# The Mish product in two halves, with the clamp and two compares between them

## Chip, cores and metric

One core of one Trainium2 chip runs the kernel. The metric is the device time of one execution, in microseconds (us); less is better. TensorE is the matrix engine (PE in the rows, its weight loads PEld), VectorE is DVE, ScalarE is ACT, GpSimd is POOL, SyncE is SP.

## What is computed

The reference is one layer of graph attention over 12,500 nodes and 200,000 edges, the edges sorted by receiver, followed by a residual sum and a layer norm. Cut to what matters:

```python
sent = nodes[senders] @ Wi + bi          # 256 columns: 8 heads of 32
recv = nodes[receivers] @ Wj + bj
x = mish(sent + recv)                    # x * tanh(softplus(x))
logits = einsum('ehk,k->eh', x, a_w) + a_b
unnorm = exp(logits - segment_max(logits, receivers)[receivers])
weights = unnorm / segment_sum(unnorm, receivers)[receivers]
out = segment_sum(sent * weights[:, :, None], receivers)
return layernorm(nodes + out)
```

The kernel computes Mish of z as a product. With e = exp(z), clamped from above at 1e9, and r = exp(-ln((1 + e)^2 + 1)), which is 1 / ((1 + e)^2 + 1), it is mish(z) = -2 (r - 0.5) z. The factor -2 lies in the score weights.

## The kernel before

**Stages.** First it projects all nodes block by block and stores `sent_rows` and `received_rows` in device memory. Then the edge stage takes nearly all of the time. It walks over 107 windows of up to 15 tiles of 128 edges. A window has four groups of tiles, `g` = 0 to 3, of 4, 4, 4 and 3 tiles (`width`). Group g holds the tiles g, g + 4, g + 8, and so on. Tiles lie side by side along the free dimension, so a group is up to 512 edges wide, and the 256 features are two halves (`hf`) of 128 partitions. So `z_ps`, `e_buf` and `h_buf` have the shape [128, 2 parities, 2 halves, 512], and one instruction over both halves has 1024 columns (768 in group 3).

**Slots.** Each engine runs its own instruction stream, in the order in which the code is written; semaphores tie the streams together. On each engine `slot(i, g)` is one step of a software pipeline; `behind(i, g, lag)` gives the window and group that lie `lag` slots behind (a negative lag: ahead). `Window.count` turns a position into the value of a semaphore. Buffers alternate by the parity of g, or by window modulo 4 (`BUFS`).

**One group's way:**

- GpSimd gathers the group's sent rows, one indirect DMA a tile (L658). It needs the buffer freed by the scatter of four windows before (`out_done`).
- TensorE makes z in PSUM (`z_ps`): transposes of the gathered rows (L889) and two matmuls that add the received rows (L892), first for half 0, then for half 1. It needs z's buffer free: `h_done` of the group two before, since the Mish product of that group reads the same parity.
- ScalarE: Exp of z into `e_buf` (L744, `exp_done`). VectorE: clamp (L1139, `cut_done`). ScalarE: Square of e + 1 (L780), Ln (L789), and in its next slot Exp(-x) (L739, `r_done`), which gives r.
- VectorE, in its next slot: the product `mish` (L1112) into `h_buf`, `h_done`.
- TensorE, two slots on: the scores (L904), `score_done`, into `lt_ps`. Later VectorE's scans find each node's maximum, ScalarE takes the Exp, VectorE multiplies the messages (L1120), and TensorE scatters them: it multiplies them by the selection matrix `sel` and adds into `acc_ps` (L951, `out_done`).
- The selection matrix of the window after: VectorE compares (L1171), one of 128x128 a tile, `sel_done`; TensorE transposes them (L925) and ScalarE copies them out (L750).

**VectorE's order in a slot** is written by hand: the product of the group before (`mish`); in slot 0 two Newton steps of the layer norm (L1081, L1086); the clamp; in slot 1 denominators; in slot 2 statistics, messages and two scans (L1160, L1161); the four compares (three in slot 3); in slot 3 a scan; then messages where they didn't go before, and in slot 3 index columns, a scan and a difference (L1208 to L1218). The compares of slot g are for group g of the next window.

**ScalarE's order** is L739 (group before), L744, L750, small copies, L780, L789.

Of the kernel before, what the change touches and what calls it, by code (L numbers as in the profile page):

```python
# [8 lines left out]
ALU = mybir.AluOpType  # L9
# [6 lines left out]
TILES = 15  # L16
GROUPS = 4
WIDE = 4
BUFS = 4
# [8 lines left out]
E_MAX = 1.0e9  # L28
# [52 lines left out]
def behind(i, g, lag):  # L81

    s = g - lag
    return i.shift(s // GROUPS), s % GROUPS


def width(g):

    return len(range(g, TILES, GROUPS))


def gnn_program(nc, x, src, dst, wi, bi, wj, bj, aw, ab, out):
# [22 lines left out]
    with ctx:  # L115
        def sb(name, shape, dt=F32):
            return ctx.enter_context(nc.sbuf_tensor(name, shape, dt))

        def sem(name):
            return ctx.enter_context(nc.semaphore(name))  # L120
# [3 lines left out]
        node_col = sb("node_col", [P, P])  # L124
# [34 lines left out]
        dl = sb("dl", [P, BUFS, TILES])  # L159
        s_buf = sb("s_buf", [P, BUFS, TILES, ROW])  # L160
        r_buf = sb("r_buf", [P, BUFS, 2, D], F32R)
        sel = sb("sel", [P, BUFS, TILES, P])
        selT = sb("selT", [P, 2, WIDE * P], F32R)
        e_buf = sb("e_buf", [P, 2, 2, WIDE * P])
        h_buf = sb("h_buf", [P, 2, 2, WIDE * P])
# [71 lines left out]
        z_ps = ctx.enter_context(nc.psum_tensor("z_ps", [P, 2, 2, WIDE * P], F32))  # L237
# [58 lines left out]
        dl_done = sem("dl_done")  # L296
# [5 lines left out]
        exp_done = sem("exp_done")  # L302
        cut_done = sem("cut_done")
# [3 lines left out]
        h_done = sem("h_done")  # L307
# [10 lines left out]
        out_done = sem("out_done")  # L318
# [511 lines left out]
        def _(pe):  # L830
# [3 lines left out]
            for c in range(0, edge_tiles, 512):  # L834
                m = min(512, edge_tiles - c)
                last = pe.matmul(pm[:, c // 512, 0:m], ones_row[0:1, :], firsts[0:1, c:c + m],
                                 start=True, stop=True)
# [34 lines left out]
            def blocks_path():  # L872

                def slot(i, g):

                    par = g % 2

                    if i.exists:
                        k, n = i.buf, width(g)
                        pe.wait_ge(selT_done, i.count(GROUPS, g + 1))  # L880
                        if g == 0:
                            pe.wait_ge(r_in[k], i.uses(16))
                        pe.wait_ge(gathered[k][g], i.uses(16 * n))
                        if i.positive(GROUPS, g - 1):
                            pe.wait_ge(h_done, i.count(GROUPS, g - 1))
                        for hf in range(2):
                            f = slice(hf * P, (hf + 1) * P)
                            for t in range(n):
                                pe.matmul(z_ps[:, par, hf, t * P:(t + 1) * P], s_buf[:, k, g + GROUPS * t, f],  # L889
                                          ident[:, :], is_transpose=True, start=t == 0, stop=False)  # L890
                            for part in range(2):
                                last = pe.matmul(z_ps[:, par, hf, 0:n * P], r_buf[:, k, part, f], selT[:, par, 0:n * P],  # L892
                                                 start=False, stop=part == 1)
                        last.then_inc(z_done, 1)

                    j, h = behind(i, g, 2)
                    if j.exists:
                        pe.wait_ge(h_done, j.count(GROUPS, h + 1))
                        if h == 0:
                            pe.wait_ge(lt_done, j.count(1, 4))  # L900
                        for hf in range(2):
                            for t in range(width(h)):
                                at_end = h == max(v for v in range(GROUPS) if t < width(v))
                                last = pe.matmul(lt_ps[32 * t:32 * t + 32, :], score_w[:, h, hf, :],  # L904
                                                 h_buf[:, par, hf, t * P:(t + 1) * P],
                                                 start=h == 0 and hf == 0, stop=at_end and hf == 1,
                                                 tile_position=(0, 32 * t))
                        last.then_inc(score_done, 1)
# [10 lines left out]
                    j, h = behind(i, g, -2)  # L919
                    if j.exists:  # L920
# [3 lines left out]
                        for t in range(width(h)):  # L924
                            last = pe.transpose(selT_ps[:, t * P:(t + 1) * P], sel[:, j.buf, h + GROUPS * t, :],  # L925
                                                ident[:, :])
# [18 lines left out]
                    j, h = behind(i, g, 10)  # L945
                    if j.exists:
# [3 lines left out]
                        for t in range(h, TILES, GROUPS):  # L950
                            last = pe.matmul(acc_ps, sel[:, j.buf, t, :], s_buf[:, j.buf, t, :],  # L951
                                             start=t == 0, stop=h == GROUPS - 1 and t + GROUPS >= TILES)
                        last.then_inc(out_done, 1)

                def body(i):
                    for g in range(GROUPS):
                        slot(i, g)
# [26 lines left out]
        def _(dve):  # L984
# [98 lines left out]
            def refine_b(before):  # L1083

                dve.wait_ge(newton, before * 4 + 1)
                dve.tensor_tensor(nt[:, 1:2], nt[:, 0:1], rs0[:, :], ALU.mult).then_inc(newton, 1)  # L1086
# [16 lines left out]

            def blocks_path():

                def mish(j, h, par):

                    w = width(h) * P
                    if j.positive(GROUPS, h - 1):
                        dve.wait_ge(score_done, j.count(GROUPS, h - 1))  # L1110
                    dve.wait_ge(r_done, j.count(GROUPS, h + 1))
                    dve.scalar_tensor_tensor(h_buf[:, par, :, 0:w], e_buf[:, par, :, 0:w], 0.5, z_ps[:, par, :, 0:w],  # L1112
                                             ALU.subtract, ALU.mult).then_inc(h_done, 1)

                def messages(j, h):

# [6 lines left out]
                def slot(i, g):  # L1123

                    par, cols = g % 2, width(g) * P
                    before, third, fourth, coming = i.shift(-1), i.shift(-3), i.shift(-4), i.shift(3)

                    j, h = behind(i, g, 1)
                    if j.exists:
                        mish(j, h, 1 - par)  # L1130

                    if g == 0 and fourth.exists:
                        refine_a(fourth.count(1))
                    if g == 0 and fourth.exists:
                        refine_b(fourth.count(1))

                    if i.exists:
                        dve.wait_ge(exp_done, i.count(GROUPS, g + 1))
                        dve.tensor_scalar(e_buf[:, par, :, 0:cols], e_buf[:, par, :, 0:cols], E_MAX, None,  # L1139
                                          ALU.min).then_inc(cut_done, 1)  # L1140

                    if g == 1 and third.exists:
                        dve.wait_ge(out_done, third.count(GROUPS, GROUPS))
# [10 lines left out]
                    j, h = behind(i, g, 8)  # L1154
# [8 lines left out]

                    j, h = behind(i, g, -4)
                    if j.exists:
                        old = j.shift(-BUFS)
                        dve.wait_ge(dl_done, j.count(1, 1))
                        if old.exists:
                            dve.wait_ge(out_done, old.count(GROUPS, h + 1))
                        for t in range(h, TILES, GROUPS):  # L1170
                            last = dve.tensor_scalar(sel[:, j.buf, t, :], node_col[:, :], dl[:, j.buf, t:t + 1], None,  # L1171
                                                     ALU.is_equal)
                        last.then_inc(sel_done, 1)

                    if g == 3 and before.exists:
# [12 lines left out]
                    j, h = behind(i, g, 8)  # L1188
# [192 lines left out]
```

## Time and profile before

| | |
|---|---|
| median of 3 runs | 2434.49 us (2433.11 to 2437.27) |
| profiled execution | 2435.07 us, span 2433.3 us |
| granted TensorE clock | 0.987 over the span, 1.00 in the edge stage |
| TensorE busy | 2318.4 us (95%) |
| VectorE busy | 2107.7 us (87%) |
| ScalarE busy | 2029.1 us (83%) |
| GpSimd busy | 1717.2 us (71%) |
| instructions | 59390 |

A row of a group gives line, engine, operation, output<-input, shape and count; then the busy time in us and the mean duration in ns; then the idle time of the engine just before these instructions, in us, with what ended it. Idle time that is put down to "issue" is time for which the profile shows no releaser. A row of the timeline gives the start, the duration, the engine and the line; xN means that N instructions are merged in it, and square brackets hold the idle time before it. Times in the timeline count from the start of the span. A row of the view by windows gives the stretch, its length, the busy us of TensorE, its weight loads, VectorE, ScalarE and GpSimd with their instruction counts, the granted clock as a share, the DMA share and GB/s.

### The profile page before, as it was taken

To read this page: it belongs to the slowest core of one execution; us is meant where nothing else is said; L and a number is where in the kernel's file an instruction comes from. 1 tells how busy PE (TensorE), PEld (TensorE's weight loads), DVE (VectorE), ACT (ScalarE), POOL (GpSimd) and SP (SyncE) were. 2 spreads that over 40 slices of the span, in tenths; PEclk is the share of its full clock that TensorE was granted. 3 is DMA by queue.
4 is the path that set the end of the run, shared out by engine and by line. 5 is a ranking of instruction groups with operands and counts; after the bars stand their busy time and mean duration, and the time that the engine had idled before them with its cause. 6 is when DMAs were issued, how large, how long until landed. Compare 5 with 4: busy or idle time off the path is not lost.

```text
span 2433.3 us, 59390 instructions
## 1 busy us (share of the span) xinstructions
PE 2318.4 (95%) x17807; PEld 1753.9 (72%) x17807; DVE 2107.7 (87%) x5175; ACT 2029.1 (83%) x2980; POOL 1717.2 (71%) x1829
## 2 busy tenths in 40 slices
PE   3997799999999999999999999999999999999997
PEld 2775577777777777777777777777777777777775
DVE  4776589988899989998999888889998999899987
ACT  1333899999999999999999999999999999999994
POOL 3555777777777777777777777777777777777770
PEclk8998899999999999999999999999999999999999
DMA  6787444444444444444444444444444444444440
GB/s 188 271 290 247 131 128 130 130 129 128 128 127 125 123 126 125 125 122 126 124 125 123 126 124 124 124 125 125 124 124 125 126 124 124 125 126 124 135 119 20
DMA packets 167463, 329.27 MB, mean 135 GB/s; under 512 B 46332, under 2 KB 92002, under 8 KB 167379
## 3 DMA queue, kind: packets, MB, share of 16 engines
q0 software_dynamic: 90208, 252.28, 34.8%
q1 hardware_dynamic: 77202, 76.35, 10.7%
q8 instruction: 26, 0.43, 0.1%
q14 instruction: 27, 0.21, 0.0%
HBM read 273.42 MB, written 56.64 MB: 136 GB/s over the span
## 4 chain that ended last, share of the span: by engine, by line
ACT 42%; DVE 29%; issue 19%; PE 6%; DMA 2%; DVEq 1%; POOL 1%; POOLq 0%; SPq 0%; ACTq 0%
ACT e_buf L780 14%; ACT e_buf L789 14%; ACT e_buf L739 14%; DVE e_buf L1139 11%; DVE h_buf L1112 4%; DVE s_buf L1120 4%; PE z_ps L849 3%; DVE sel L1171 2%; DVE fwd L1177 2%; DVE top L1212 2%; DMA received_rows<-rhl 1%; PE pm L951 1%; DVE nt L1081 1%; DVE dl L1208 1%; DMA xt<-in_x_dram 1%
## 5 line engine op out<-in xcount | busy, mean ns | idle before, releaser
L658 POOL DMA_INDIRECT s_buf<-sent_rows,src_i x1605 | 1597.5, 995 | 548.9 <-issue 500.1
L951 PE MATMUL pm<-s_buf,sel 128*128 128x264 f32 x3210 | 795.1, 390 | 2.1 <-DVE y L1182 2.1
L1112 DVE SCALAR_TENSOR_TENSOR h_buf<-e_buf,z_ps 128x1024 f32<-128x1024 f32 (+1 forms) x428 | 494.1, 1155 | 224.1 <-ACT e_buf L739 217.3
L951 PEld LDWEIGHTS pm<-s_buf,sel 128*128 128x128 f32 x3210 | 583.8, 192 | 80.3 <-issue 3.1
L892 PE MATMUL z_ps<-selT,r_buf 128*128 128x512 f32 (+1 forms) x1712 | 586.4, 424 | 0.0
L780 ACT ACTIVATE e_buf<-e_buf 128x1024 f32<-128x1024 f32 (+1 forms) x428 | 430.7, 1006 | 180.2 <-DVE e_buf L1139 180.2
L889 PE MATMUL z_ps<-ident,s_buf 128*128 128x128 f32 x3210 | 500.7, 276 | 37.5 <-DVE h_buf L1112 17.4
L889 PEld LDWEIGHTS z_ps<-ident,s_buf 128*128 128x128 f32 x3210 | 386.4, 141 | 194.8 <-ACT selT L750 75.3
L1120 DVE TENSOR_TENSOR s_buf<-s_buf,pm 128x1024 f32<-128x1024 f32 (+1 forms) x428 | 486.8, 1137 | 0.2 <-ACT s_buf L769 0.2
L739 ACT ACTIVATE e_buf<-e_buf 128x1024 f32<-128x1024 f32 (+1 forms) x428 | 429.8, 1004 | 13.6
L789 ACT ACTIVATE e_buf<-e_buf 128x1024 f32<-128x1024 f32 (+1 forms) x428 | 430.6, 1006 | 10.3
L744 ACT ACTIVATE e_buf<-z_ps 128x1024 f32<-128x1024 f32 (+1 forms) x428 | 407.9, 953 | 4.5 <-PE z_ps L892 4.5
L1171 DVE TENSOR_SCALAR sel<-node_col,dl 128x128 f32<-128x128 f32 x1605 | 356.6, 295 | 0.0
L1139 DVE TENSOR_SCALAR e_buf<-e_buf 128x1024 f32<-128x1024 f32 (+1 forms) x428 | 283.8, 663 | 7.8 <-ACT e_buf L744 7.8
L904 PE MATMUL pm<-h_buf,score_w 128*32 128x128 f32 x6420 | 275.5, 279 | 0.0
L925 PE MATMUL pm<-ident,sel 128*128 128x128 f32 x1605 | 270.3, 288 | 0.8 <-ACT selT L750 0.8
L904 PEld LDWEIGHTS pm<-h_buf,score_w 128*32 128x32 f32 x6420 | 160.4, 109 | 143.8 <-issue 143.4
L892 PEld LDWEIGHTS z_ps<-selT,r_buf 128*128 128x128 f32 x1712 | 260.6, 192 | 0.0
L750 ACT ACTIVATE selT<-pm 128x512 fp32r<-128x512 f32 (+1 forms) x428 | 240.8, 563 | 2.2 <-PE pm L925 2.1
L925 PEld LDWEIGHTS pm<-ident,sel 128*128 128x128 f32 x1605 | 168.4, 141 | 69.4 <-issue 63.7
L849 PE MATMUL z_ps<-w_part,xT_part 128*128 128x512 f32 x588 | 165.8, 420 | 17.7 <-DVE xT_part L1050 17.5
L849 PEld LDWEIGHTS z_ps<-w_part,xT_part 128*128 128x128 f32 x588 | 106.5, 195 | 43.6 <-DVE xT_part L1050 22.1
(108 smaller groups left out, 1510.0 us busy)
## 6 DMA issues: line engine op xcount, KB each, us to landing
r_buf<-received_rows SPq DMA_DIRECT2D x107, 256.0 KB, 2.8
s_buf<-sent_rows,src_i POOLq DMA_INDIRECT x1605
received_rows<-rhl POOLq DMA_DIRECT2D x98, 256.0 KB, 3.3
x_buf<-in_x_dram SPq DMA_DIRECT2D x106, 128.0 KB, 2.1
out_dram<-y_buf SPq DMA_DIRECT2D x106, 128.0 KB
sent_rows<-sr POOLq DMA_DIRECT2D x98, 128.0 KB, 3.1
xt<-in_x_dram SPq DMA_DIRECT2D x97, 128.0 KB, 3.5
sel<-dst_padded POOLq DMA_DIRECT2D x3, 781.5 KB, 6.0
```

Of the source, the lines that this page charges most:

```text
L658: pool.indirect_dma_start(out=s_buf[:, k, t, 0:D], out_offset=None, in_=s_dram, in_offset=bass.IndirectOffsetOnAxis(ap=src_i[:, k, t:t + 1 ...
L739: act.activation(e_buf[:, 1 - par, :, 0:w], e_buf[:, 1 - par, :, 0:w], ACT.Exp, scale=-1.0).then_inc(r_done, 1)
L780: act.activation(e_buf[:, par, :, 0:cols], e_buf[:, par, :, 0:cols], ACT.Square, bias=1.0).then_inc(sq_done, 1)
L789: act.activation(e_buf[:, par, :, 0:cols], e_buf[:, par, :, 0:cols], ACT.Ln, bias=1.0).then_inc(ln_done, 1)
L889: pe.matmul(z_ps[:, par, hf, t * P:(t + 1) * P], s_buf[:, k, g + GROUPS * t, f], ident[:, :], is_transpose=True, start=t == 0, stop=False)
L892: last = pe.matmul(z_ps[:, par, hf, 0:n * P], r_buf[:, k, part, f], selT[:, par, 0:n * P], start=False, stop=part == 1)
L904: last = pe.matmul(lt_ps[32 * t:32 * t + 32, :], score_w[:, h, hf, :], h_buf[:, par, hf, t * P:(t + 1) * P], start=h == 0 and hf == 0, sto ...
L925: last = pe.transpose(selT_ps[:, t * P:(t + 1) * P], sel[:, j.buf, h + GROUPS * t, :], ident[:, :])
L951: last = pe.matmul(acc_ps, sel[:, j.buf, t, :], s_buf[:, j.buf, t, :], start=t == 0, stop=h == GROUPS - 1 and t + GROUPS >= TILES)
L1112: dve.scalar_tensor_tensor(h_buf[:, par, :, 0:w], e_buf[:, par, :, 0:w], 0.5, z_ps[:, par, :, 0:w], ALU.subtract, ALU.mult).then_inc(h_don ...
L1120: dve.tensor_tensor(sent, sent, weights[:, :, :, None].broadcast_to([P, width(h), HEADS, HD]), ALU.mult).then_inc(msg_done, 1)
L1139: dve.tensor_scalar(e_buf[:, par, :, 0:cols], e_buf[:, par, :, 0:cols], E_MAX, None, ALU.min).then_inc(cut_done, 1)
```

## The change

VectorE's product of a group becomes two instructions, one per half of the features, each of which raises `h_done`; the semaphore now counts two a group. Between the two stand, in this order, the first two compares of the slot (tiles g and g + 4) with their waits, and the clamp. The other compares (two, in slot 3 one) stay in their place. The Newton steps `refine_a` and `refine_b` come behind the second half. On TensorE the wait for z's buffer is split: before half 0 of z it asks for the first half of the product, before half 1 for the second. The scores wait for both.

```diff
--- before.py
+++ after.py
@@ -881,9 +881,9 @@
                         if g == 0:
                             pe.wait_ge(r_in[k], i.uses(16))
                         pe.wait_ge(gathered[k][g], i.uses(16 * n))
-                        if i.positive(GROUPS, g - 1):
-                            pe.wait_ge(h_done, i.count(GROUPS, g - 1))
                         for hf in range(2):
+                            if i.positive(2 * GROUPS, 2 * (g - 2) + hf + 1):
+                                pe.wait_ge(h_done, i.count(2 * GROUPS, 2 * (g - 2) + hf + 1))
                             f = slice(hf * P, (hf + 1) * P)
                             for t in range(n):
                                 pe.matmul(z_ps[:, par, hf, t * P:(t + 1) * P], s_buf[:, k, g + GROUPS * t, f],
@@ -895,7 +895,7 @@
 
                     j, h = behind(i, g, 2)
                     if j.exists:
-                        pe.wait_ge(h_done, j.count(GROUPS, h + 1))
+                        pe.wait_ge(h_done, j.count(2 * GROUPS, 2 * h + 2))
                         if h == 0:
                             pe.wait_ge(lt_done, j.count(1, 4))
                         for hf in range(2):
@@ -1103,14 +1103,18 @@
 
             def blocks_path():
 
-                def mish(j, h, par):
+                def mish(j, h, par, hf):
 
                     w = width(h) * P
-                    if j.positive(GROUPS, h - 1):
+                    if hf == 0 and j.positive(GROUPS, h - 1):
                         dve.wait_ge(score_done, j.count(GROUPS, h - 1))
                     dve.wait_ge(r_done, j.count(GROUPS, h + 1))
-                    dve.scalar_tensor_tensor(h_buf[:, par, :, 0:w], e_buf[:, par, :, 0:w], 0.5, z_ps[:, par, :, 0:w],
+                    dve.scalar_tensor_tensor(h_buf[:, par, hf, 0:w], e_buf[:, par, hf, 0:w], 0.5, z_ps[:, par, hf, 0:w],
                                              ALU.subtract, ALU.mult).then_inc(h_done, 1)
+
+                def compare(j, t):
+
+                    return dve.tensor_scalar(sel[:, j.buf, t, :], node_col[:, :], dl[:, j.buf, t:t + 1], None, ALU.is_equal)
 
                 def messages(j, h):
 
@@ -1127,17 +1131,30 @@
 
                     j, h = behind(i, g, 1)
                     if j.exists:
-                        mish(j, h, 1 - par)
+                        mish(j, h, 1 - par, 0)
+
+                    j, h = behind(i, g, -4)
+                    if j.exists:
+                        old = j.shift(-BUFS)
+                        dve.wait_ge(dl_done, j.count(1, 1))
+                        if old.exists:
+                            dve.wait_ge(out_done, old.count(GROUPS, h + 1))
+                        compare(j, h)
+                        compare(j, h + GROUPS)
+
+                    if i.exists:
+                        dve.wait_ge(exp_done, i.count(GROUPS, g + 1))
+                        dve.tensor_scalar(e_buf[:, par, :, 0:cols], e_buf[:, par, :, 0:cols], E_MAX, None,
+                                          ALU.min).then_inc(cut_done, 1)
+
+                    j, h = behind(i, g, 1)
+                    if j.exists:
+                        mish(j, h, 1 - par, 1)
 
                     if g == 0 and fourth.exists:
                         refine_a(fourth.count(1))
                     if g == 0 and fourth.exists:
                         refine_b(fourth.count(1))
-
-                    if i.exists:
-                        dve.wait_ge(exp_done, i.count(GROUPS, g + 1))
-                        dve.tensor_scalar(e_buf[:, par, :, 0:cols], e_buf[:, par, :, 0:cols], E_MAX, None,
-                                          ALU.min).then_inc(cut_done, 1)
 
                     if g == 1 and third.exists:
                         dve.wait_ge(out_done, third.count(GROUPS, GROUPS))
@@ -1163,13 +1180,8 @@
 
                     j, h = behind(i, g, -4)
                     if j.exists:
-                        old = j.shift(-BUFS)
-                        dve.wait_ge(dl_done, j.count(1, 1))
-                        if old.exists:
-                            dve.wait_ge(out_done, old.count(GROUPS, h + 1))
-                        for t in range(h, TILES, GROUPS):
-                            last = dve.tensor_scalar(sel[:, j.buf, t, :], node_col[:, :], dl[:, j.buf, t:t + 1], None,
-                                                     ALU.is_equal)
+                        for t in range(h + 2 * GROUPS, TILES, GROUPS):
+                            last = compare(j, t)
                         last.then_inc(sel_done, 1)
 
                     if g == 3 and before.exists:
```

## Rows read from the trace of the kernel before

**Rows 1.** Page: chain by engine. Windows: a steady stretch, busy time per engine.

```profile
ACT 42%; DVE 29%; issue 19%; PE 6%; DMA 2%; DVEq 1%; POOL 1%; POOLq 0%; SPq 0%; ACTq 0%
...
1000.00:1400.00 400.00, 394.25 (x3161) 298.12 (x3160) 360.48 (x893) 362.02 (x516) 296.19 (x299) 1.00 0.43 125
```

**Rows 2.** Groups: three by shape, 600 to 2300 us; then Square, whole run (page).

```profile
L658 POOL DMA_INDIRECT s_buf<-sent_rows,src_i x1268 | 1263.8, 997 | 437.0 <-issue 403.1 <-PE pm L951 34.0
...
L1112 DVE SCALAR_TENSOR_TENSOR h_buf<-e_buf,z_ps 128x1024 f32<-128x1024 f32 x254 | 310.2, 1221 | 154.0 <-ACT e_buf L739 153.0 <-PE pm L904 1.0
...
L1112 DVE SCALAR_TENSOR_TENSOR h_buf<-e_buf,z_ps 128x768 f32<-128x768 f32 x84 | 80.2, 955 | 7.7 <-ACT e_buf L739 5.0
...
L780 ACT ACTIVATE e_buf<-e_buf 128x1024 f32<-128x1024 f32 (+1 forms) x428 | 430.7, 1006 | 180.2 <-DVE e_buf L1139 180.2
```

**Rows 3.** Timeline, slot 2: start us, us, engine line operation [idle before it].

```profile
1505.04 1.06 ACT L739 ACTIVATE e_buf<-e_buf 128x1024 f32<-128x1024 f32 x1
...
1506.01 1.01 ACT L744 ACTIVATE e_buf<-z_ps 128x1024 f32<-128x1024 f32 x1
1506.20 1.22 DVE L1112 SCALAR_TENSOR_TENSOR h_buf<-e_buf,z_ps 128x1024 f32<-128x1024 f32 x1 [0.51 <-ACT e_buf L739]
...
1507.34 0.69 DVE L1139 TENSOR_SCALAR e_buf<-e_buf 128x1024 f32<-128x1024 f32 x1
...
1508.06 1.06 ACT L780 ACTIVATE e_buf<-e_buf 128x1024 f32<-128x1024 f32 x1 [0.56 <-DVE e_buf L1139]
...
1510.24 1.06 ACT L739 ACTIVATE e_buf<-e_buf 128x1024 f32<-128x1024 f32 x1
```

**Rows 4.** Timeline: the end of slot 3, and slot 0.

```profile
1514.89 0.84 ACT L739 ACTIVATE e_buf<-e_buf 128x768 f32<-128x768 f32 x1
...
1515.50 0.29 DVE L1218 TENSOR_TENSOR diff<-logit,top 128x128 f32<-128x128 f32 x1
...
1515.84 0.95 DVE L1112 SCALAR_TENSOR_TENSOR h_buf<-e_buf,z_ps 128x768 f32<-128x768 f32 x1
...
1517.00 0.69 DVE L1139 TENSOR_SCALAR e_buf<-e_buf 128x1024 f32<-128x1024 f32 x1
...
1517.67 0.89 DVE L1171 TENSOR_SCALAR sel<-node_col,dl 128x128 f32<-128x128 f32 x4
...
1518.45 0.15 DVE L1096 TENSOR_TENSOR rs<-nt,rs 128x1 f32<-128x1 f32 x1
```

**Rows 5.** Timeline of TensorE: z of groups 3, 0, 1; then the Exp.

```profile
1507.54 0.31 PEld L889 LDWEIGHTS z_ps<-ident,s_buf 128*128 128x128 f32 x3 [0.52 <-issue]
...
1508.11 0.42 PEld L889 LDWEIGHTS z_ps<-ident,s_buf 128*128 128x128 f32 x3
...
1512.75 0.42 PEld L889 LDWEIGHTS z_ps<-ident,s_buf 128*128 128x128 f32 x4 [0.48 <-ACT selT L750]
...
1519.53 0.71 PE L892 MATMUL z_ps<-selT,r_buf 128*128 128x512 f32 x2
...
1520.87 1.01 ACT L744 ACTIVATE e_buf<-z_ps 128x1024 f32<-128x1024 f32 x1
```

**Rows 6.** Timeline of GpSimd's gathers, with VectorE's compares and TensorE's scatters.

```profile
1507.00 1.14 POOL L658 DMA_INDIRECT s_buf<-sent_rows,src_i  x1 [0.30 <-issue]
...
1509.70 0.95 POOL L658 DMA_INDIRECT s_buf<-sent_rows,src_i  x1 [0.30 <-issue]
...
1510.05 0.91 DVE L1171 TENSOR_SCALAR sel<-node_col,dl 128x128 f32<-128x128 f32 x4
...
1707.10 1.95 PE L951 MATMUL pm<-s_buf,sel 128*128 128x264 f32 x8
...
1709.85 0.94 POOL L658 DMA_INDIRECT s_buf<-sent_rows,src_i  x1 [0.62 <-issue]
...
1732.61 2.03 PE L951 MATMUL pm<-s_buf,sel 128*128 128x264 f32 x8
...
1737.43 0.94 POOL L658 DMA_INDIRECT s_buf<-sent_rows,src_i  x1 [0.97 <-issue]
```

## Prediction before the run

> **What bounds the kernel now.** I read the page's table and its chain that ended last first. The chain is ScalarE 42%, VectorE 29%, "issue" 19%, TensorE only 6%, although TensorE is busy 98.6% of a steady stretch [rows 1]. A matmul's busy time overlaps its neighbours', so the chain counts for more: the bound is a loop between ScalarE and VectorE, once per slot. Then I read the groups by shape: a window has 15 gathers, and 1268 gathers in 1700 us are 84.5 windows, so a window takes 20.11 us, or four slots of about 5 us [rows 2]. Last I read the timeline of one slot. The last Exp (L739) starts at 1505.04, the Mish product (L1112) at 1506.20, the clamp (L1139) at 1507.34, Square (L780) at 1508.06, and the next L739, after Square and Ln, at 1510.24: one round of 5.20 us. ScalarE stands idle for 0.56 us ahead of Square, for want of the clamp [rows 3]; over the run that idle time is 180.2 us [rows 2]. VectorE has 154.0 us of idle time ahead of the full-width product in the steady stretch [rows 2]. So the time from L739 to the clamp is paid in full. The clamp itself also needs the first Exp (L744), which runs 1506.01 to 1507.02.
>
> **The change, part by part.**
>
> *One product becomes two halves.* A product of 1024 columns takes 1221 ns, one of 768 takes 955 ns [rows 2]: 266 ns for 256 columns, so 1.04 ns a column and 157 ns fixed. A half of 512 should take 0.69 us. The next VectorE instruction starts 0.08 us before a product's end (1506.20 + 1.22 - 1507.34 [rows 3]), so a half holds the queue for 0.61 us, two for 1.22 instead of 1.14: +0.08 us of VectorE a slot. No row shows a half alone. Its bounds are 0.57 us (half of 1.14, no fixed cost) and 0.77 us (0.61 and the whole 157 ns paid again); I take 0.61, since the two shapes give the line directly. The Trainium skill (Perfetto Trace Analysis, Optimizing Scalar/DVE Operations) gives some 125 ns of engine time fixed for VectorE on PSUM. By it a half would hold (1.14 - 0.125) / 2 + 0.125 = 0.63 us, an estimate; 0.02 us a slot are 8 us over the run, taken from the 65 below, which stays above the cap that I come to. The rows go before it.
>
> *Two compares ahead of the clamp.* Four compares start at 1517.67 and the next instruction at 1518.45: 0.195 us each, two are 0.39 [rows 4]. They are moved, not added.
>
> *The clamp's new start, in full slots.* From the product's start: 0.61 + 0.39 = 1.00 us instead of 1.14, a gain of 0.14. The other condition is L744. The product starts 0.10 us behind L739's end, and L744 ends 0.92 behind it, so the clamp could start 1.02 behind that end and will at 1.10 [rows 3]. The compares thus lie almost wholly in time that the clamp would have waited anyway. Bounds: by 0.57 the gain stops at 0.22 (L744); by 0.77 it is -0.02.
>
> *Slots 1 and 2* gain 0.14 each. *Slots 3 and 0* go together. In slot 3 VectorE has a long row of small instructions. Its last (L1218) starts at 1515.50 and takes 0.29, and the next product starts at 1515.84, 0.11 behind L739's end at 1515.73 [rows 4]. With the usual overlap VectorE could have started it at about 1515.71: 0.13 us of slack. It now comes 0.08 later, L739 0.14 earlier, so the product gains only 0.05. In slot 0 the Newton steps (L1081, L1086) stood between product and clamp: 1.16 us from 1515.84 to 1517.00. The half of 384 columns holds 0.48, compares 0.39, so 0.87: 0.29 gained, and L744 (ready 1.02 behind L739's end, so 0.39 earlier than the clamp's old start) allows it. Together 0.34. The Newton steps move behind the second half; y is stored later, hidden by the 1 us for which VectorE is idle ahead of slot 1. The sum is 0.14 + 0.14 + 0.34 = 0.62 us a window. With 105 of 107 windows (the first and last fill and drain) that is 65 us.
>
> *What comes later.* The second half ends after the clamp, at 1.00 + 0.61 + 0.69 = 2.30 us from the first one's start instead of 1.22. Behind it are queued the Newton steps, the denominators, messages and the other compares; messages and compares are wanted two slots on. The one who waits is TensorE, which needs the second half's PSUM columns for the z of two groups on. Its two new waits are placed per half, so the first half of z may start earlier and the second starts later. In slot 3 the first half now starts at 1507.54, 0.12 behind the product's end, and the second at 1508.11 [rows 5]. The second would now be allowed at 1506.20 + 2.30 + 0.12 = 1508.62: half a us later. It comes back, for there is a wait of 0.48 before z of group 0 at 1512.75 [rows 5]. But the slack further on is small: z of group 1 ends at 1520.24, and its Exp (L744) starts at 1520.87 [rows 5].
>
> So a second loop has to be added up, once round a window: from z of group 1 ready, Exp to clamp 0.10 + 1.12, clamp 0.72, Square 1.09, Ln 1.09, L739 to product 1.16, half 0.61, compares 0.39, clamp 0.61, second half and signal 0.81, then TensorE from the second half of z(3) to the end of z(1): 1520.24 - 1508.11 - 0.48 of wait = 11.65. The sum is 19.35 us. It lies under 20.11 - 0.62 = 19.49, by only 0.14.
>
> *GpSimd's gathers.* Fifteen gathers a window come at a pitch of 1.25 us or more. Over the steady stretch GpSimd's idle time is 437.0 us, of which 1268 x 0.30 = 380 come with every issue; 57 us are left [rows 2]. A 0.97 us gap every fourth window (0.67 over the rest, 21 times, 14 us) is not a wait: the scatter before it had long ended [rows 6]. The other 43 us are waits for a freed buffer: such a gather starts 0.80 us behind the end of the scatter (L951), as 1709.85 behind 1709.05 [rows 6]. So GpSimd has only 43 / 1700 = 2.5% to give: it can't do a window in less than 20.11 x 0.975 = 19.61 us. That is above the 19.49 that the first loop would allow. The change doesn't touch a gather, and so the gain is capped at 0.50 us a window, 53 us in all.
>
> What can raise this floor is the clamp: a gather that spans it took 1.14 us, one that spans four compares 0.95 [rows 6]. The Trainium skill (SBUF — State Buffer, SBUF: two separate sides) says that VectorE's two-port operations lock GpSimd out while it writes descriptors, which speaks against compares joined to the clamp. By it a gather could be held through 1.00 us instead of 0.61. In the rows the compares alone hold none, so the sum adds nothing.
>
> **Sum.** The loops reach 65 us, GpSimd stops them at 53. TensorE, which then waits for a gather here and there and has under 1% of slack, should cost some of it again; I take 7 us, from bounds of 0 and the 20 us that 0.2 us a window would be. The profiled execution took 2435.07 us (span 2433.3), 0.6 over the median of 2434.49. 2435.1 - 53 + 7 = 2389.
>
> **The rivals.**
>
> 1. *The loop's gain comes in full:* GpSimd's waits are longer than I counted, or gathers collide less with the clamp. 2435 - 65 = 2370, down to 2363 if a half costs 0.57. For it: the issue gap of 0.30 may hide waiting. Against: gathers without a wait show the same 0.30. Chance 0.22.
>
> 2. *TensorE takes part of it:* its second halves wait in more slots than slot 3, and half the 0.50 us is lost: 2400 to 2428. For it: 98.6% busy. Chance 0.15.
>
> 3. *Nothing moves:* a half costs 0.75 us or more, or the gathers get longer by 0.5 us a window, 0.12 in each slot, because compares and clamp stand in one run of 1.00 us: 0.5 x 105 = 53 us, which cancels the gain. Then 2430 to 2439. The second is the rule on two-port operations that the Trainium skill's SBUF page states. Against it are the line through two shapes and the gather over compares. Chance 0.08, of which 0.04 for the gathers.
>
> 4. *Slower:* the second loop, through TensorE. Its place is the second half of z waiting for the late half of the product; it decides when its 19.35 grows past 20.11, that is by 0.76 us a window. An extra stall of 0.4 us in z of groups 0 and 1 each would do: TensorE, held in the middle of z, can't load weights ahead. Each further 0.1 us costs 10 us; with 1.0 us of stalls, 20.35 a window, 2460. For it: the late release, 1.08 us after the old one. Against: TensorE has 1.0 us of visible waits a window before z, and the late half falls into them in three slots. Chance 0.13.
>
> **How the numbers follow.** The forecast (2380 to 2400, the GpSimd floor binds) has 0.42. Rival 1 has 0.22, rival 2 0.15, rival 3 0.08, rival 4 0.13. The likeliest is 2389. The range 2366 to 2433 holds the forecast, nearly all of rival 1, rival 2 and a part of 3. A measurement of this kernel can tell about 0.2% (5 us) from no change. Faster by over 0.2%: 0.42 + 0.22 + 0.15, less a little, and a part of rival 3: 0.80. Within 0.2%: 0.07. Slower: 0.13.
>
> **What would show it.** After: products of about 690 and 556 ns, 856 of them; the clamp 1.00 us behind the first half's start and still not behind L744; ScalarE's idle time before Square down from 180 us to about 120; a window in 19.6 us; GpSimd's waits for L951 nearly gone, its gathers back to back, and some waits of z for a gather; a stall before the second half of z in slot 3 of up to 0.5 us. I am wrong if a half takes 0.75 us, if the clamp then waits for L744 by more than 0.1 us, or if L744 is seen to wait for z: then TensorE is the bound and the gain is gone.

## The result, and the profile after

The changed kernel took 2451.51 us (median of 4, 2449.97 to 2455.15) beside 2434.49 us: ratio 1.007 (1.0054 to 1.0086), 0.7% slower. The forecast was 2389 us with a range of 2366 to 2433 us; the result lies above it, on the other side of the kernel before.

The page of the kernel after, the lines that answer to [rows 1] and [rows 2]:

```profile
PE 45%; ACT 22%; DVE 17%; issue 11%; DMA 2%; POOL 1%; DVEq 1%; POOLq 0%; SPq 0%; ACTq 0%
...
L658 POOL DMA_INDIRECT s_buf<-sent_rows,src_i x1605 | 1562.3, 973 | 602.8 <-issue 494.3
...
L1112 DVE SCALAR_TENSOR_TENSOR h_buf<-e_buf,z_ps 128x512 f32<-128x512 f32 (+1 forms) x856 | 553.3, 646 | 200.1 <-ACT e_buf L739 116.0
L780 ACT ACTIVATE e_buf<-e_buf 128x1024 f32<-128x1024 f32 (+1 forms) x428 | 430.6, 1006 | 182.2 <-DVE e_buf L1147 179.0
```

ScalarE's idle time ahead of Square did not fall: 182.2 us after 180.2. But it is spread otherwise, as the view of waits shows (engine, line, waited for: us in total, times, longest):

```profile
ACT e_buf L780 <- DVE e_buf L1147: 179.0, 287, 4.0
...
DVE h_buf L1112 <- issue: 84.1, 44, 3.7
```

The 84.1 us is new: VectorE stood ahead of a product and the profile names nothing that it waited for. The narrow Square of group 3 comes once a window, so its starts give the windows. In the timeline of ScalarE, kernel after:

```profile
1442.08 0.85 ACT L780 ACTIVATE e_buf<-e_buf 128x768 f32<-128x768 f32 x1 [0.41 <-DVE e_buf L1147]
1461.66 0.84 ACT L780 ACTIVATE e_buf<-e_buf 128x768 f32<-128x768 f32 x1 [0.41 <-DVE e_buf L1147]
1484.56 0.84 ACT L780 ACTIVATE e_buf<-e_buf 128x768 f32<-128x768 f32 x1 [0.34 <-DVE e_buf L1147]
1504.17 0.84 ACT L780 ACTIVATE e_buf<-e_buf 128x768 f32<-128x768 f32 x1 [0.41 <-DVE e_buf L1147]
1524.02 0.85 ACT L780 ACTIVATE e_buf<-e_buf 128x768 f32<-128x768 f32 x1 [0.41 <-DVE e_buf L1147]
```

The windows take 19.58, 22.90, 19.61 and 19.85 us. Three of four are faster than the 20.11 of before, and one is 3.1 us slower than its neighbours. Four windows are one turn of the code's loop. (In the kernel before, three windows of a turn take 20.07 to 20.12 us and the one at the turn 20.43, 20.17 on average from 600 to 2200 us.) The timeline of VectorE at that turn:

```profile
1464.23 0.29 DVE L1230 TENSOR_TENSOR diff<-logit,top 128x128 f32<-128x128 f32 x1
1467.39 0.55 DVE L1112 SCALAR_TENSOR_TENSOR h_buf<-e_buf,z_ps 128x384 f32<-128x384 f32 x1 [2.88 <-issue]
1467.87 0.47 DVE L1117 TENSOR_SCALAR sel<-node_col,dl 128x128 f32<-128x128 f32 x2
1468.26 0.68 DVE L1147 TENSOR_SCALAR e_buf<-e_buf 128x1024 f32<-128x1024 f32 x1
1469.87 0.55 DVE L1112 SCALAR_TENSOR_TENSOR h_buf<-e_buf,z_ps 128x384 f32<-128x384 f32 x1 [0.92 <-issue]
```

L739 had ended at 1464.26 (1463.42 + 0.84), so the first half was free to start. It came 3 us later; a second gap, of 0.92, follows ahead of the second half. Gaps of more than 1.2 us stand at 22 turns, from 485 to 2204 us, and nowhere in that stretch of the kernel before. The table of queues names a suspect: queue 14 carries instructions. First the kernel before, then the kernel after:

```profile
q14 instruction: 27, 0.21, 0.0%
```

```profile
q14 instruction: 137, 1.12, 0.1%
```

That is 110 packets more, five for each of the 22 turns. In the trace some of them lie at the gaps: three in the stretch from 1460 to 1472 us, around the gap, and none from 1440 to 1452 us.

### The profile page after: what moved, and what is told of

Same layout as the page of the kernel before. It is cut to its first block, busy times and chain, and to the rows that moved or that the text cites. A ratio compares the mean times of both kernels' runs of the same rounds, so it can differ in the third digit from the quotient of the medians.

```text
span 2450.1 us, 60439 instructions
## 1 busy us (share of the span) xinstructions
PE 2306.1 (94%) x17807; PEld 1759.0 (72%) x17807; DVE 2143.7 (87%) x5603; ACT 2033.7 (83%) x2980; POOL 1682.5 (69%) x1829
## 3 DMA queue, kind: packets, MB, share of 16 engines
q0 software_dynamic: 90208, 252.28, 34.6%
## 4 chain that ended last, share of the span: by engine, by line
PE 45%; ACT 22%; DVE 17%; issue 11%; DMA 2%; POOL 1%; DVEq 1%; POOLq 0%; SPq 0%; ACTq 0%
PE pm L951 14%; PE z_ps L892 7%; PE z_ps L889 7%; ACT e_buf L789 7%; ACT e_buf L739 7%; ACT e_buf L780 7%; DVE e_buf L1147 5%; PE pm L904 5%; PE pm L925 5%; DVE sel L1117 4%; DVE h_buf L1112 3%; PE z_ps L849 3%; DVE s_buf L1124 1%; DMA received_rows<-rhl 1%; PE pm L941 1%
## 5 line engine op out<-in xcount | busy, mean ns | idle before, releaser
L658 POOL DMA_INDIRECT s_buf<-sent_rows,src_i x1605 | 1562.3, 973 | 602.8 <-issue 494.3
L951 PE MATMUL pm<-s_buf,sel 128*128 128x264 f32 x3210 | 793.5, 389 | 2.1 <-DVE y L1194 2.1
L1112 DVE SCALAR_TENSOR_TENSOR h_buf<-e_buf,z_ps 128x512 f32<-128x512 f32 (+1 forms) x856 | 553.3, 646 | 200.1 <-ACT e_buf L739 116.0
L951 PEld LDWEIGHTS pm<-s_buf,sel 128*128 128x128 f32 x3210 | 582.9, 192 | 79.9 <-issue 3.1
L780 ACT ACTIVATE e_buf<-e_buf 128x1024 f32<-128x1024 f32 (+1 forms) x428 | 430.6, 1006 | 182.2 <-DVE e_buf L1147 179.0
L739 ACT ACTIVATE e_buf<-e_buf 128x1024 f32<-128x1024 f32 (+1 forms) x428 | 430.0, 1005 | 13.6
L1117 DVE TENSOR_SCALAR sel<-node_col,dl 128x128 f32<-128x128 f32 x1605 | 426.5, 309 | 0.0
L744 ACT ACTIVATE e_buf<-z_ps 128x1024 f32<-128x1024 f32 (+1 forms) x428 | 408.4, 954 | 3.8 <-PE z_ps L892 3.7
L1147 DVE TENSOR_SCALAR e_buf<-e_buf 128x1024 f32<-128x1024 f32 (+1 forms) x428 | 298.4, 697 | 7.4 <-ACT e_buf L744 7.4
```

The costliest lines, as they stand in the source:

```text
L658: pool.indirect_dma_start(out=s_buf[:, k, t, 0:D], out_offset=None, in_=s_dram, in_offset=bass.IndirectOffsetOnAxis(ap=src_i[:, k, t:t + 1 ...
L739: act.activation(e_buf[:, 1 - par, :, 0:w], e_buf[:, 1 - par, :, 0:w], ACT.Exp, scale=-1.0).then_inc(r_done, 1)
L780: act.activation(e_buf[:, par, :, 0:cols], e_buf[:, par, :, 0:cols], ACT.Square, bias=1.0).then_inc(sq_done, 1)
L1112: dve.scalar_tensor_tensor(h_buf[:, par, hf, 0:w], e_buf[:, par, hf, 0:w], 0.5, z_ps[:, par, hf, 0:w], ALU.subtract, ALU.mult).then_inc(h_ ...
L1117: return dve.tensor_scalar(sel[:, j.buf, t, :], node_col[:, :], dl[:, j.buf, t:t + 1], None, ALU.is_equal)
```

## The experiments

Four runs of each kernel against the kernel before on the same chip (`before_fill48`: ten). Differences between two of these kernels were taken on different chips; the kernel before differed by at most 3 us between them.

| kernel | us | ratio to before | window in a steady stretch, us |
|---|---|---|---|
| `after_fill16` | 2383.32 | 0.9792 (0.9775 to 0.9808) | 19.69 |
| `after_fill8` | 2498.32 | 1.0269 (1.0251 to 1.0286) | 19.6 to 19.9, at the turn 24.6 to 25.5 |
| `before_fill32` | 2526.81 | 1.0384 (1.0367 to 1.0402) | 20.1, at the turn 24.5 to 25.1 |
| `before_fill48` | 2434.65 | 1.0004 (0.9994 to 1.0013) | not read |
| `less_tensor` | 2379.81 | 0.9778 (0.9761 to 0.9794) | 19.68 |
| `less_gpsimd` | 2382.73 | 0.9789 (0.9773 to 0.9805) | 19.70 |
| `less_both` | 2383.27 | 0.9795 (0.9779 to 0.9811) | 19.72 |
| `halves_only` | 2348.76 | 0.9655 (0.9639 to 0.9671) | 19.33 |
| `z_waits_both` | 2445.13 | 1.0044 (1.0028 to 1.0061) | 20.24 |
| `one_compare` | 2363.54 | 0.9702 (0.9686 to 0.9718) | 19.49 |
| `newton_late` | 2407.36 | 0.9880 (0.9864 to 0.9897) | 19.90 |
| `halves_nofill` | 2420.80 | 0.9938 (0.9921 to 0.9955) | 19.3 to 19.4, at the turn 22.2 to 22.7 |

### Where VectorE's code lies

Four kernels add nothing but instructions (16, 8, 32 or 48) at the very start of VectorE's program:

```diff
+            for _ in range(16):
+                dve.sem_inc(dve_passed, 1)
             dve.memset(score_w[:, :, :, :], 0.0).then_inc(s_dve_const, 1)
```

Counted in VectorE's built program (its instructions in their order, waits and register work included), the loop is 289 instructions long in the kernel after (its head at instruction 613, its branch back at 901) and 273 in the kernel before (582 to 854). The second gap stands ahead of instruction 624, the second half of the product. The Trainium skill (Runtime: NRT & Kernel Launch, Instruction fetch mechanics) says that instructions are fetched in blocks of 256, of which an engine like VectorE holds two, and that a taken branch to a place outside them has to fetch it first. If a block begins at 624, the next by that figure begins at 880. The kernel before reaches over one of them, the kernel after over both.

`after_fill16` (629 to 917, one border).

> The changed kernel with 16 semaphore increments put at the very start of VectorE's program, where it waits for a transfer anyway, so that the window loop's code lies 16 instructions further on. Nothing in the loop differs. Theory A (the loss is at the loop's turn: VectorE's instructions for the loop's head are fetched again each time, because the longer code now reaches over one block more): the 2.9 us gaps ahead of the first half of 384 columns vanish, a window stays at 19.6 to 19.9 us also at the turn, and the time is 2451.5 - 22 turns x 3.2 us = 2381 us (2372 to 2390). Theory B (TensorE and the late second half bound it, the recorded rival 4): nothing changes, 2451 us.

`after_fill8` (621 to 909, both).

> The same with 8 increments: a control for the filler itself. The second of the two gaps at a turn comes ahead of the second half of the product, 11 instructions behind the loop's head; by theory A a block of instructions begins there, so 8 more don't bring the head into the next block and 16 do. Theory A: still a gap at each turn, 2451 us (2445 to 2458). If the filler acts through something else (timing of the start), it should give half of what 16 give: 2415. Theory B: 2451 us.

`before_fill32` (614 to 886, both).

> The kernel before, with 32 increments at the start of VectorE's program: its loop, 273 instructions long against 289, then starts within one instruction of where that of the changed kernel starts and reaches over the same block borders. Theory A: gaps of 2 to 4 us ahead of the product of group 3 at 22 turns and 2434.5 + 22 x 3 = 2500 us (2480 to 2510). Theory B: 2435 us.

`before_fill48` (630 to 902, one).

> The kernel before with 48 increments: the loop's head is then in the next block. Theory A: no gaps, 2435 us (2432 to 2438), whatever 32 did. Theory B: 2435 us. If the filler costs time by itself, it shows here.

Sixteen instructions that do nothing took 68.2 us away; eight added 47 instead. The kernel before, moved by 32, lost 94 us, and moved by 48 nothing. Two of the four missed their ranges: `after_fill8` was expected where the changed kernel is and `before_fill32` at 2510 us at most. Where the code lies explains both. With 8 the first half is instruction 625, so the border at 624 lies ahead of it too, and both fetches come in one gap of 5.3 us on average, where the changed kernel has 2.95 and 0.87 with work between them. In `before_fill32` instruction 624 is the clamp, and there the second gap stands:

```profile
1338.16 0.95 DVE L1114 SCALAR_TENSOR_TENSOR h_buf<-e_buf,z_ps 128x768 f32<-128x768 f32 x1 [3.44 <-issue]
...
1340.35 0.69 DVE L1141 TENSOR_SCALAR e_buf<-e_buf 128x1024 f32<-128x1024 f32 x1 [0.97 <-issue]
```

In these two kernels TensorE stood idle for 1.8 to 3.3 us at a turn, and its clock fell as well (granted 0.50, its level of 1.2 GHz, for 3.4 us at a time): at 20 of 22 turns with 8 increments and nine times with 32. In the changed kernel and in `halves_nofill` it did not fall in that stretch. It cost little: with 8, four windows take 83.9 us where the clock fell and 83.8 where it did not.

The waits and the queue of `after_fill16`:

```profile
DVE h_buf L1114 <- ACT e_buf L739: 115.0, 300, 2.9
ACT e_buf L780 <- DVE e_buf L1149: 109.8, 280, 0.8
```

```profile
q14 instruction: 27, 0.22, 0.0%
```

The gaps and the 110 packets are gone together, and ScalarE's idle time before Square fell from 180 to 110 us. So it is shown that the loss hangs on where the loop's code lies, and not on what the loop does. On the stall the traces agree with the skill's page: gaps with five instruction packets a turn where two borders are crossed, none where one is. They do not fix the size of a block. The 110 packets carry 0.91 MB, some 8 KB each, and every kernel's loop here reaches over 752 too, so borders at 624, 752 and 880 would fit the runs as well.

`halves_nofill` is the control from the other side: a kernel without the moved compares, its loop at 613 to 901.

> First half, clamp, second half, all compares at the old place, without the 16 increments: the loop's code lies where the changed kernel has it. Theory of the loop's turn: 22 gaps of some 3 us as there, 2349 + 22 x 3.1 = 2417 us (2408 to 2430). If the gap belonged to the compares' new place: 2349 us.

It lost 72.0 us against the same kernel with 16 increments, near the 68.2 above. The compares have no part in the gap. Instruction 624 is the second Newton step (L1086) here, and it is the one that starts 0.8 to 0.9 us late at each turn: a third kernel in which the second gap stands at 624.

### Which engine sets the window then

```diff
--- less_tensor
-                            for part in range(2):
-                                last = pe.matmul(z_ps[:, par, hf, 0:n * P], r_buf[:, k, part, f], selT[:, par, 0:n * P],
-                                                 start=False, stop=part == 1)
+                            last = pe.matmul(z_ps[:, par, hf, 0:n * P], r_buf[:, k, 0, f], selT[:, par, 0:n * P],
+                                             start=False, stop=True)
--- less_gpsimd
-                    for t in range(g, TILES, GROUPS):
+                    pool.dma_start(s_buf[:, k, g, 0:D], s_dram[g * P:(g + 1) * P, :]).then_inc(gathered[k][g], 16)
+                    for t in range(g + GROUPS, TILES, GROUPS):
```

`less_tensor`.

> The changed kernel with 16 increments ahead (2383 us), and TensorE relieved: the matmuls that add the low part of the received rows (part 1) are left out, 8 of 16 a window, some 0.3 us each, so 2.5 to 2.9 us a window less on TensorE. Leaves out that low-order part of recv. Theory G (GpSimd's gathers set the 19.6 us window, as the prediction had it): nothing gained, 2378 to 2386 us. Theory T (TensorE, now 59% of the chain of waits, sets it): the window falls to what GpSimd allows or to the 19.47 us of the ScalarE-VectorE loop, 2360 to 2373 us.

`less_gpsimd`.

> The same start, and GpSimd relieved: one gather of each group (4 of 15 a window) is replaced by a plain load of the same size from fixed rows, issued by GpSimd at 0.54 us where a gather holds it for 0.95, so 1.6 us a window less. Leaves out the right sender rows for those tiles. Theory G: the window falls to 19.47 us, 2360 to 2372 us. Theory T: 2378 to 2386 us.

`less_both`.

> Both reliefs together (leaves out the low part of recv and the right rows of four tiles). Both theories: the loop of ScalarE and VectorE alone is left, 19.47 us a window by its sum, 2357 to 2367 us. If this too stays near 2383, neither engine is the floor and the loop's sum was too small.

All three stayed within 4 us of 2383. `less_tensor` alone would have spoken for GpSimd and `less_gpsimd` alone for TensorE; `less_both` refutes both. GpSimd was truly relieved, for it now waits for TensorE's scatters 228 us in the steady stretch, after 26 us in `after_fill16` (waits of `less_gpsimd`, 600 to 2200 us):

```profile
POOL s_buf L657 <- PE pm L952: 228.2, 223, 1.6
```

Neither GpSimd nor TensorE sets the 19.69 us, although TensorE has 59% of the chain that ended last in `after_fill16`. What is left is the loop of ScalarE and VectorE, whose sum of 19.47 to 19.49 was too small by 0.2. That this loop sets the pace is an inference from what is left. Most of the 0.2 can be found in the traces: the window of before is 20.17 us and not 20.11, and the clamp grew from 698 to 721 ns in three slots and from 566 to 603 in the fourth, 0.11 us a window.

### The compares, the clamp and the Newton steps

`halves_only` puts all compares back behind, `one_compare` leaves one between:

```diff
--- one_compare (halves_only: both lines go, and the waits with them)
                         compare(j, h)
-                        compare(j, h + GROUPS)
...
-                        for t in range(h + 2 * GROUPS, TILES, GROUPS):
+                        for t in range(h + GROUPS, TILES, GROUPS):
```

`halves_only`.

> The changed kernel with 16 increments ahead, but all compares at their old place: first half, clamp, second half. The clamp then waits for the first Exp and comes 0.92 us behind the first half instead of 1.00, with VectorE idle for 0.31 us in between. Loops: 0.22 us gained in slots 1 and 2, in slots 3 and 0 some 0.42 because VectorE's row of small work gets 0.3 us later. If the floor of 19.6 us is another engine's, the place of the compares is worth nothing: 2380 to 2386 us. If VectorE's row in slot 3 decides: 2395 to 2410 us.

`one_compare`.

> The changed kernel with 16 increments ahead, but one compare between first half and clamp, three behind. The clamp could start 0.80 us behind the first half and the first Exp is ready at 0.92, so the compare lies wholly in a wait. If the two compares cost only by overrunning that wait (by 0.08 us and what follows in slot 3): as halves_only or better, 2343 to 2352 us. If a compare ahead of the clamp has a price of its own (a clamp stretched from 0.69 us, as rows with 0.78 to 0.83 us in the changed kernel suggest): between the two, 2358 to 2374 us.

With all compares behind the clamp the kernel is 34.6 us faster again, the fastest of all and below both of the ranges expected; with one it lies between. So compares ahead of the clamp have a price. A first part is that the wait was shorter than the sum had it. In slot 3 the first Exp (L744) has 768 columns and is done after 0.79 us. Slot 3 of `halves_only`, then of `after_fill16`:

```profile
1515.80 0.79 ACT L744 ACTIVATE e_buf<-z_ps 128x768 f32<-128x768 f32 x1
...
1516.67 0.55 DVE L1140 TENSOR_SCALAR e_buf<-e_buf 128x768 f32<-128x768 f32 x1
```

```profile
1519.51 0.79 ACT L744 ACTIVATE e_buf<-z_ps 128x768 f32<-128x768 f32 x1
...
1520.70 0.55 DVE L1149 TENSOR_SCALAR e_buf<-e_buf 128x768 f32<-128x768 f32 x1
```

Without compares the clamp starts 0.08 us behind the end of L744, with two 0.40. In the other slots it starts 0.03 to 0.13 us behind it without compares and 0.12 to 0.19 with two. A second part stands in the rows of the wide clamp (by shape, 600 to 2200 us): `halves_only`, then `one_compare`, then `after_fill16`:

```profile
L1140 DVE TENSOR_SCALAR e_buf<-e_buf 128x1024 f32<-128x1024 f32 x248 | 171.8, 693 | 22.5 <-ACT e_buf L744 21.6
```

```profile
L1148 DVE TENSOR_SCALAR e_buf<-e_buf 128x1024 f32<-128x1024 f32 x246 | 183.4, 745 | 3.8
```

```profile
L1149 DVE TENSOR_SCALAR e_buf<-e_buf 128x1024 f32<-128x1024 f32 x244 | 175.9, 721 | 0.0
```

The clamp behind compares takes 28 to 52 ns longer on average, and VectorE's idle time ahead of it shrinks from 22.5 us to 3.8 and 0.0. The stretching goes with GpSimd's gathers, by when the clamp starts and not by how many gathers there are (with fewer, in `less_gpsimd`, it took 751 ns). In `after_fill16` the 82 wide clamps that start 0.52 to 0.85 us behind the start of a gather take 794 ns, the other 162 take 684. In the kernel before it is the same with 20 clamps of 793 ns and 217 of 689, and `halves_only` has none that start there. `newton_late`, below, has no compare ahead of its clamp and 41 such clamps of 816 ns; a gather and its clamp:

```profile
1540.87 0.94 POOL L658 DMA_INDIRECT s_buf<-sent_rows,src_i  x1 [0.30 <-issue]
...
1541.51 0.82 DVE L1134 TENSOR_SCALAR e_buf<-e_buf 128x1024 f32<-128x1024 f32 x1
```

A clamp that starts 0.25 to 0.55 us behind a gather's start keeps its 0.69 us, and the gather grows instead: in the kernel before to 1.10 us at 0.3 and to 1.27 us at 0.5. So by the traces the compares lengthen the clamp by moving it to another place in the gather; no run moves the gathers alone. How the 34.6 us split between the two parts no run shows either.

In `halves_only` a window takes 19.33 us at the turn too, and TensorE has the chain that ended last, which suggests, but does not show, that it sets the pace there:

```profile
PE 90%; DMA 3%; issue 2%; POOL 2%; DVE 2%; ACT 1%; POOLq 0%; SPq 0%; DVEq 0%; ACTq 0%
```

`newton_late` moves `refine_a` and `refine_b` of the kernel before behind the clamp, and nothing else:

```diff
-                    if g == 0 and fourth.exists:
-                        refine_a(fourth.count(1))
-                    if g == 0 and fourth.exists:
-                        refine_b(fourth.count(1))
-
                     if i.exists:
                         dve.wait_ge(exp_done, i.count(GROUPS, g + 1))
                         ...
+                    if g == 0 and fourth.exists:
+                        refine_a(fourth.count(1))
+                    if g == 0 and fourth.exists:
+                        refine_b(fourth.count(1))
```

> The kernel before, with nothing changed but the two Newton steps of slot 0, which go behind the clamp. By the prediction's sum they are 0.29 us of slot 0's 1.16 between product and clamp; L744 is ready 0.25 ahead of the old start, so the clamp comes 0.25 us earlier once a window: 105 x 0.25 = 26 us, 2408 us (2404 to 2415). If VectorE's row in slots 3 and 0 isn't what the sum has: 2425 to 2435 us. The loop has the length of before, at its place.

It came out at 2407.36, 28.7 us below the kernel before on the same chip.

### The late second half and TensorE

```diff
+                        if i.positive(2 * GROUPS, 2 * (g - 2) + 2):
+                            pe.wait_ge(h_done, i.count(2 * GROUPS, 2 * (g - 2) + 2))
                         for hf in range(2):
-                            if i.positive(2 * GROUPS, 2 * (g - 2) + hf + 1):
-                                pe.wait_ge(h_done, i.count(2 * GROUPS, 2 * (g - 2) + hf + 1))
```

`z_waits_both`.

> The changed kernel with 16 increments ahead (2383 us), but TensorE waits for both halves of the product before it starts z. By the prediction's numbers z of group 3 then starts at 1508.62 on its clock instead of with the second half there, so its first half (0.57 us) no longer lies ahead of the wait: the loop through TensorE grows from 19.35 to 19.9 us and more than the 19.69 that a window takes. If that loop is as read: 2400 to 2415 us. If TensorE has more slack than the rows showed (the recorded rival 4 was then far off): 2383 to 2388 us.

It cost 61.8 us, twice the most that was expected: a window of 20.24 us, 0.55 more. TensorE then waits some 0.5 us in three slots of four, 237 times and 122.3 us from 600 to 2200 us; with the split wait it does so 33 times and for 14.5 us. A slot 2 of `after_fill16`, in which TensorE makes z of group 3, is the answer to [rows 3] and [rows 5]:

```profile
1513.49 1.06 ACT L739 ACTIVATE e_buf<-e_buf 128x1024 f32<-128x1024 f32 x1
...
1514.45 1.01 ACT L744 ACTIVATE e_buf<-z_ps 128x1024 f32<-128x1024 f32 x1
1514.65 0.69 DVE L1114 SCALAR_TENSOR_TENSOR h_buf<-e_buf,z_ps 128x512 f32<-128x512 f32 x1 [0.33 <-ACT e_buf L739]
...
1515.64 0.69 DVE L1149 TENSOR_SCALAR e_buf<-e_buf 128x1024 f32<-128x1024 f32 x1
1515.83 0.47 PEld L889 LDWEIGHTS z_ps<-ident,s_buf 128*128 128x128 f32 x3
...
1516.25 0.68 DVE L1114 SCALAR_TENSOR_TENSOR h_buf<-e_buf,z_ps 128x512 f32<-128x512 f32 x1
...
1516.98 0.31 PEld L889 LDWEIGHTS z_ps<-ident,s_buf 128*128 128x128 f32 x3 [0.41 <-DVE h_buf L1114]
```

The first half takes 0.69 us, the clamp starts 0.99 behind it, the second half ends at 1516.93, and z's second half starts 0.05 later after a wait of 0.41.

## Why the prediction was wrong

**The step that failed** is the price of the split in instructions. "The change, part by part" has "two for 1.22 instead of 1.14: +0.08 us of VectorE a slot" and stops there: it counts an instruction's time on the engine and not its room in the program. The loop grew by 16 instructions and the code ahead of it by 31. At 22 turns VectorE then stood still for 3.8 us (84.1 us in all), and each turn cost the kernel 3.1 us, 68.2 us in all. None of the four rivals had it, and the rows of before showed no such gap on VectorE. The remedy shows its size: with the loop's code moved the change takes 2383.32 us, 6 below the forecast. That nearness is partly luck, as the terms below show.

**Halves** were right: 0.69 and 0.55 us where 0.69 and 0.56 were forecast, the clamp 0.99 us behind the first half where it was 1.00. The 19.49 us of the loop's sum are seen too, but only between turns: there the windows take 19.4 to 19.5 us in the first half of the run with 16 increments, and 20.2 at the turn.

**The Newton steps** were right: 0.25 to 0.29 us a window were 28.7 us by themselves.

**The compares** were wrong. "The compares thus lie almost wholly in time that the clamp would have waited anyway" was worked out for full slots alone. In slot 3 the clamp waits for a shorter Exp, and with the compares it also falls more often on the end of a gather; together they cost 34.6 us. With the compares left behind the gain would have been larger.

**GpSimd's floor** of 19.61 us was wrong, and that 19.69 landed near it was luck. In `halves_only` GpSimd does a window in 19.33 us. The 0.97 us gap at its turn, taken for fixed, is not there (no gather there waits longer than 0.3 us), and a gather took 984 ns instead of 997. The 43 us that the sum took for waits on a freed buffer are 34.0 in its own row [rows 2]. The forecast's mechanism is refuted: right sum, wrong limiter. The gather that was read as spanning four compares [rows 6] overlaps them only for its last 0.60 us.

**Rival 4** named the right sign for the wrong cause. The loop through TensorE did not decide; relieving TensorE by eight matmuls a window gave 3.5 us. But its sum of 19.35 was too short: with both halves waited for it should have been 19.92 (0.57 more) and was 20.24. The split of TensorE's wait, which the prediction treated as a detail, is worth 61.8 us.

**Of the observables** that the prediction named, the clamp, the halves and the stall in slot 3 came out, the stall in 33 windows of some 80. The idle time before Square fell only where the code fits (110 us, forecast about 120). GpSimd's waits for L951 were forecast to be nearly gone and hardly changed (26.3 us in `after_fill16`, 30.9 in the kernel before, from 600 to 2200 us).

## What to carry to other kernels

When a change lengthens a loop's code, count its instructions on every engine and where the loop begins and ends, and look at the turn of the loop and at the instruction queue's packets before reading anything else; a few idle instructions far ahead won 2.8% here and lost 3.8%. Two floors worked out from idle time can both be false: relieve the engine that seems to be the floor and see. Before a wait is filled with other work, read how long it is in every slot, the narrow one too, and look what the instruction behind it will then collide with: here the same clamp took 0.69 or 0.79 us by when it started.

## What the runs showed of the hardware

VectorE's loop of 273 to 289 instructions turned without a visible gap where it crossed one of the two borders at 624 and 880, and with gaps of 3.8 to 5.3 us in all where it crossed both. The price depends on the place: 68 us over 22 turns with the head 11 instructions ahead of the border at 624, 115 us with the head 3 ahead (`after_fill8` against `after_fill16`). On the kernel before, 10 ahead, it was 94 us. Each turn brought five instruction packets.

A clamp of 1024 columns and a gather that GpSimd issues hold each other up, and the times at which they start decide which of the two pays: 0.79 us for the clamp instead of 0.68 where it starts 0.52 to 0.85 us behind the gather, up to 1.30 us for the gather instead of 0.95 where it starts some 0.5 us behind (`after_fill16`).
